# Three of the thirteen products of a gated recurrence made by GpSimd instead of VectorE, with the forget gates in PSUM

## What was changed

Rows 4, 6 and 8 of the first batch are copied by ScalarE from PSUM to SBUF, GpSimd multiplies them with the key vector, and VectorE's scan reads the result. The first batch's forget gates are written back to PSUM bank 2, where their projection lay, and stay there until its last scan; the replicated rows go round three banks instead of four. The second batch keeps its gates in SBUF and its products on VectorE.

```diff
-                return (n + 3) % 4 if kind == "rep" else (7, 4)[n % 2]
+                return (3, 0, 1)[n % 3] if kind == "rep" else (7, 4)[n % 2]
...
+        TAKEN = (4, 6, 8)
+        def taken_row(n):
+            return (og, osq, orr)[TAKEN.index(n)][:]
+        def used_count(b, n):
+            return sum(i not in TAKEN for i in range(NR if b else n + 1)) + (n + 1 if b else 0)
+        def forget(b):
+            return fgt[:] if b else PS[:, FIRST_BANKS["zf"], :]
...
+                if kind == "rep" and not b and n in TAKEN:
+                    return "rep_moved", TAKEN.index(n) + 1
-                return ("rep_used", NR * b + n + 1) if kind == "rep" else ("m_ready", state_read(b, n))
+                return ("rep_used", used_count(b, n)) if kind == "rep" else ("m_ready", state_read(b, n))
+            if item == "zf" and not b:
+                return "kv_ready", DH
...
 # ScalarE
+            def taken_copy(i):
+                act.wait_ge(s["rep_ready"], TAKEN[i] + 1)
+                copy(taken_row(TAKEN[i]), PS[:, front_bank(0, ("rep", TAKEN[i])), :], "rep_moved")
...
-                step(A(fgt[:], bank["zf"], ACT.Sigmoid, bias=delta_col), "f_ready")
+                step(A(forget(b), bank["zf"], ACT.Sigmoid, bias=delta_col), "f_ready")
                 act.wait_ge(s["gh_ready"], b + 1)
                 copy(gateh, bank["gh"][0:DH, :], "ghc_ready")
...
+                if not b:
+                    taken_copy(0)
                 act.wait_ge(s["g2_ready"], b + 1)
...
             right_sides(0)
+            taken_copy(1)
             act.wait_ge(s["ld_late"], 16 * N_LATE)
...
             copy(vx.rearrange("p k b n -> p (k b n)"), PS[:, 5, :], "vx_sb")
+            taken_copy(2)
             context_keys(range(2))
...
 # GpSimd
+            def taken_product(i):
+                pool.wait_ge(s["rep_moved"], i + 1)
+                pool.wait_ge(s["kvec_ready"], 1)
+                row = taken_row(TAKEN[i])
+                Gp.tensor_tensor(row, (kc if TAKEN[i] < NK else kbeta)[:], row, ALU.mult).then_inc(s["taken_ready"], 1)
+            taken_product(0)
             pool.wait_ge(s["ld_late"], 16 * N_LATE)
...
             step(last, "w3_ready")
+            taken_product(1)
...
             step(Gp.tensor_tensor(rcL[:], rcomb[:], f(rcH[:]), ALU.subtract), "rc_ready")
+            taken_product(2)
...
 # VectorE
-                dve.wait_ge(s["rep_used"], NR * b + n + 1)
+                if b or n not in TAKEN:
+                    dve.wait_ge(s["rep_used"], used_count(b, n))
+                else:
+                    dve.wait_ge(s["taken_ready"], TAKEN.index(n) + 1)
+                    added = taken_row(n)
...
-                emit(V.tensor_tensor_scan(Akk[:, n, :] if n < NK else Akv[:, n - NK, :], fgt[:], added, 0.0,
+                emit(V.tensor_tensor_scan(Akk[:, n, :] if n < NK else Akv[:, n - NK, :], forget(b), added, 0.0,
...
-                        product(b, n + 1, places[(n + 1) % 3])
+                        if n + 1 not in TAKEN:
+                            product(b, n + 1, places[(n + 1) % 3])
```

More of the change, by code:

```diff
@@ L204, in decoder_layer @@
         f_ready gate_ready qt_ready qsq_ready qcp_ready kinv_ready qinv_ready kvec_ready qss_ready kd_ready
-        rep_ready rep_used rep_sb eliminated zeros_ready kk_ready tr_ready m_ready solved qsT_ready okv_ready oT_ready og_ready
+        rep_ready rep_used rep_moved taken_ready rep_sb eliminated zeros_ready kk_ready tr_ready m_ready solved qsT_ready okv_ready oT_ready og_ready
         ogsq_ready ogms_ready ogr_ready attn_ready attny_ready stats_ready rstd_ready last_stats last_rstd x1_ready x1T_ready x1T_sb
@@ L821, in _ @@
             x2_transposes(0)
-            pe.wait_ge(s["rep_used"], 2 * NR)
+            pe.wait_ge(s["rep_used"], used_count(1, NR - 1))
             pe.wait_ge(s["m_ready"], 2 * NM)
@@ L959, in right_sides @@
                 else:
-                    act.wait_ge(s["rep_used"], NR + KEPT + 5)
+                    act.wait_ge(s["rep_used"], used_count(1, KEPT + 4))
                     copy(dst, qtok.rearrange("p (g i) -> p i g", i=DH), "act_chain")
```

## The program it belongs to

```python
# first of three sublayers; b=2 batches, n=512 tokens, h=16 heads of dh=8
q, k, v = x @ Wq, x @ Wk, x @ Wv              # as b, n, h, dh; q and k L2-normalised
log_f = log_sigmoid(x @ Wf + delta); beta = sigmoid(x @ Wbet)
def step(h_kk, h_kv):                          # over the tokens
    bkt = beta * kt
    h_kk = exp(log_f) * h_kk + outer(bkt, kt)  # 8 x 8 a head
    h_kv = exp(log_f) * h_kv + outer(bkt, vt)
    ot = solve(h_kk + diag(lamb), qt) @ h_kv   # 30 steps of conjugate gradients
out = rms_norm(o * gate) @ Wo
# then cross-attention, then a mixture of 16 experts, each with a residual and a layer norm
```

## Where the time went without the edit

| what | value |
|---|---|
| time, median of 3 runs | 385.86 us (384.03 to 386.95) |
| the profiled execution: its time, its span | 384.23 us, 382.5 us |
| busy share PE, DVE, ACT, POOL | 89%, 80%, 61%, 44% |
| the chain that ended last: PE, DVE, ACT, POOL | 70%, 17%, 8%, 1% |
| granted TensorE clock, mean | 0.961 |

### One profiled run, no edit

The page is one execution under the profiler, slowest core; times in us unless marked ns, Lnnn a source line. Parts: engine busy times, 40 slices in busy tenths (PEclk is TensorE's granted clock), DMA queues, the critical chain, the costliest instruction groups (busy, mean ns, idle before and its releaser), DMA issues.

```text
span 382.5 us, 5340 instructions
## 1 busy us (share of the span) xinstructions
PE 339.5 (89%) x1712; PEld 241.7 (63%) x1712; DVE 304.5 (80%) x558; ACT 234.3 (61%) x416; POOL 167.4 (44%) x178
## 2 busy tenths in 40 slices
PE   8996644877979789999999998899899999999994
PEld 4353111233533558999777898459798888888874
DVE  3799999877999889999868787464586688888865
ACT  3574559325348475565378526674775878777864
POOL 4920876700500005343315189405557896345413
PEclk9999565899999999999999999999999999999998
DMA  6000000000310001131113234103323222332222
GB/s 196 31 0 3 0 0 1 0 0 3 110 56 0 2 0 53 59 108 59 56 57 123 99 110 170 54 2 110 112 82 88 83 81 86 110 111 76 65 55 57
DMA packets 19180, 23.59 MB, mean 62 GB/s; under 512 B 6696, under 2 KB 8640, under 8 KB 19152
## 3 DMA queue, kind: packets, MB, share of 16 engines
q1 hardware_dynamic: 19152, 23.25, 19.3%
HBM read 22.68 MB, written 0.56 MB: 61 GB/s over the span
## 4 chain that ended last, share of the span: by engine, by line
PE 70%; DVE 17%; ACT 8%; issue 3%; POOL 1%; ACTq 0%; DVEq 0%; POOLq 0%
PE PS L714 14%; PE PS L700 7%; PE PS L701 7%; PE PS L702 7%; PE PS L732 3%; PE PS L733 3%; PE PS L734 3%; PE PS L491 3%; DVE PS L1316 3%; PE PS L575 2%; PE PS L588 2%; DVE nmx L1528 2%; PE PS L554 2%; PE PS L542 2%; PE PS L581 2%
## 5 line engine op out<-in xcount | busy, mean ns | idle before, releaser
L1266 POOL TENSOR_TENSOR w1H<-wrep,onesq 128x512 fp32r<-128x512 f32 x32 | 41.5, 1297 | 165.5 <-PE PS L702 118.6
L1055 ACT ACTIVATE hid<-PS,b_sb 128x512 f32<-128x512 f32 x72 | 48.6, 687 | 46.1 <-PE PS L702 45.6
L714 PEld LDWEIGHTS PS<-wrep,hid 128*128 128x128 f32 x544 | 70.6, 191 | 6.5 <-issue 1.7
L714 PE MATMUL PS<-wrep,hid 128*128 128x128 f32 x544 | 71.7, 275 | 0.4 <-ACT hid L1055 0.4
L700 PE MATMUL PS<-x2H,w1H 128*128 128x512 f32 x126 | 55.2, 438 | 0.2 <-ACT hid L1055 0.2
L701 PE MATMUL PS<-x2L,w1H 128*128 128x512 f32 x126 | 49.5, 393 | 0.0
L702 PE MATMUL PS<-x2H,w1L 128*128 128x512 f32 x126 | 49.5, 392 | 0.0
L1730 DVE TENSOR_TENSOR OsbR<-PS,hidR 128x512 fp32r<-128x512 f32 x56 | 38.7, 691 | 12.8 <-ACT hidR L1069 11.1
L1065 ACT ACTIVATE PS<-PS,b_sb 128x512 f32<-128x512 f32 x56 | 37.1, 662 | 16.9 <-PE PS L702 12.8
L1268 POOL TENSOR_TENSOR w1L<-wrep,w1H 128x512 fp32r<-128x512 f32 x32 | 41.8, 1308 | 2.5
L491 PE MATMUL PS<-xT_sb,wrep 128*128 128x512 f32 x52 | 28.7, 659 | 8.7 <-ACT PS L895 5.1
(11 more groups left out here) (304 smaller groups left out, 704.0 us busy)
## 6 DMA issues: line engine op xcount, KB each, us to landing
wrep<-in_w1T SPq DMA_DIRECT2D x32, 256.0 KB, 2.8
wrep<-in_w2T SPq DMA_DIRECT2D x18, 256.0 KB, 2.6
gateT<-gate_rows SPq DMA_DIRECT2D x14, 256.0 KB, 3.2
Akk<-in_w2T SPq DMA_DIRECT2D x4, 256.0 KB, 3.8
Akv<-in_w2T SPq DMA_DIRECT2D x4, 256.0 KB, 3.9
M<-in_w2T SPq DMA_DIRECT2D x4, 256.0 KB, 3.6
xT_sb<-in_xT SPq DMA_DIRECT2D x2, 256.0 KB, 2.8
x_sb<-in_xTok SPq DMA_DIRECT2D x1, 512.0 KB
```

What stands on the lines that cost most here:

```text
L714: last = mm(PS[:, y_bank(u), t * P:(t + 1) * P], hid[:, u % 2, c, t * P:(t + 1) * P], w2_sb[:, u % 2, c, :], start=(c == 0), stop=(c == FC ...
L1055: A(hid[:, u % 2, c, :], PS[:, h_bank(b, n), :], ACT.Gelu, bias=b1_sb[:, u % 2, c:c + 1]).then_inc(s["gelu_ready"], 1)
L1266: Gp.tensor_tensor(chunks(w1H), chunks(w1_sb), bc(onesq[:], 1, FC), ALU.mult).then_inc(wh_ready[k], 1)
```

## On the chip

Slower: a run takes 0.67% more time than it did.

| what | before | after |
|---|---|---|
| median, 20 runs each | 385.47 us (383.96 to 386.95) | 387.06 us (386.16 to 390.13) |
| ratio of times | | 1.0067 (95%: 1.0049 to 1.0085), +2.6 us (1.9 to 3.3) |
| the profiled execution: time, span | 384.23 us, 382.5 us | 388.46 us, 386.7 us |

A forecast was written before the change was run, and what follows sets the result against it. The prediction took the chain through TensorE and ScalarE into row 10 to bound the first batch's recurrences. Delays of about 0.6, 0.3 and 0.1 us made 385.9 + 1.0 = 386.9; it predicted 386.6 us, range 383.8 to 388.4.

The forecast's parts named there:

- VectorE saves 0.50 us a product: First batch's products and scans on VectorE: each of three products taken away saves 1.71 - 1.21 = 0.50 us, 1.5 us in all.
- ScalarE's copy of row 6 on the chain: ScalarE's second copy, between the right sides and the regularisation, on the chain into row 10: about 0.6 us later.
- The bank given to the gates: PSUM banks of the replicated rows: with one bank fewer, rows 3 and 4 wait for the product before, about 0.3 us.
- The copy of row 8: ScalarE's third copy, after the context values: adds about 0.1 us to row 10's delay.
- The sum of 1.0 us: Row 10 comes 1.0 us later, at about 31.2 us; the last scan ends at about 37.7 us.
- GpSimd in time: GpSimd has time for a product of about 1.3 us before each scan that needs it.
- the slower outcome that the forecast named: GpSimd's products beside VectorE's scans take twice 1.3 us, all three scans wait: 3 x 1.3 us more, 390.8 us.
- 1.5 + 0.6 us would come off: Case that row 10 does not hold the chain: 1.5 + 0.6 us less, 383.8 us.
- elimination starts behind it and passes this on: Elimination, behind the last scan, starts later and passes the 1.0 us on: 385.9 + 1.0 = 386.9 us.
- The main term: Wait for row 10 in the first batch's recurrences: the row comes 1.0 us later, and so does the last scan's end.

## Looking back

### Why the prediction was right on the sign and short on the size

The forecast was no gain: three VectorE products less, but all ahead of a wait for row 10, which would come later; 386.6 us. The measured median is 387.06 us, 1.6 us above the 385.47 us of before; by the ratio of all runs, 1.0067 (1.0049 to 1.0085), the kernel became 2.6 us slower.

**The main cause.** The kernel is slower because row 10 came later. Its replication (TensorE writes each of the thirteen rows into PSUM for VectorE's product), made behind ScalarE's work, set the end of the recurrences before (VectorE stood 0.62 us for it) and after (2.26 us for row 9 and 1.23 us for row 10). The change took 3 x 0.58 us from VectorE ahead of that point, where it only lengthened the wait, and brought row 10 later: from the first product to the end of the last scan took 24.29 us instead of 23.10, 1.19 us more. Put alone into the old kernel, a delay of this size cost 1.4 us (0.6 to 2.1) of time, about half of the 2.6 us; the rest is open. The two parts of the delay were isolated. With gates in PSUM and three banks alone the stretch grew by 0.48 us. With ScalarE's copy of row 6 moved off the chain, behind the regularisation, it fell by 0.63 us from 24.29. And with rows 8 to 11 replicated earlier, and row 8 copied earlier, the stretch with the moved products was 21.22 us, against 22.37 us with all products on VectorE in the same order: only there did the change give back time, 1.15 us. That version took 0.9973 (0.9949 to 0.9996) of the kernel before.

**Step by step.** That VectorE saves 0.50 us a product: it was 0.58 us, as a scan followed a scan after 1.13 us instead of 1.71. ScalarE's copy of row 6 on the chain, 0.6 us: 0.63. The bank given to the gates, 0.3 us: 0.48. The copy of row 8, 0.1 us: what is left of 1.19 is 0.1, and one group of context-key matmuls behind that copy takes 1.48 us instead of 1.39. The sum of 1.0 us was 1.19. GpSimd in time, 1.3 us a product: 1.26 to 1.27 us, and none held a scan, so the slower outcome that the forecast named, GpSimd at twice its time holding three scans, 390.8 us, did not come. That 1.5 + 0.6 us would come off if row 10 did not hold the chain: in the earlier order of rows the stretch was 1.88 us shorter than before, and the time about 1.0 us.

**The step that failed** is "elimination starts behind it and passes this on", the last step of the sum: the recurrence's 1.0 us was carried to the end of the kernel unchanged. More arrived than was passed on. The delay put alone into the old kernel, by idle matmuls of 1.2 us (stretch 24.35 us), cost 1.4 us (0.6 to 2.1); the change cost 2.6 us (1.9 to 3.3). The change thus cost more than its 1.19 us; whether it also cost more than the delay alone is not settled, as the two intervals overlap. Two things are seen behind the recurrence. At the second step of the elimination, which VectorE and GpSimd share, VectorE stands 0.64 to 0.66 us in the three kernels traced with the moved products and 0.23 to 0.25 us in the five without. GpSimd's two long instructions ahead of it took 2.55 to 2.56 us each before and after, and its result was there 0.51 us before VectorE began (0.09 us before the change); VectorE then waited for nothing that the profile shows. Why is open; in these three traces, and only there, an 8-KB transfer of instructions comes just behind this point instead of ahead of the first step. The other part seen is a half-clock stretch at the score maxima, worth 1.23 us where it was measured; it stands in the traces of all three kernels with the moved products and in none of the five without, but that is one trace of each, and the 20 runs after spread from 386.16 to 390.13 us. It is not shown that the change brings it about rather than chance.

The main term, then, was found and slightly under-sized; what the change costs further down was left out of the sum.

### What to carry to other kernels

Before work is taken from the engine that looks busiest, find the last wait of its stage that another engine ends: work removed ahead of it turns into waiting, and every copy or bank that pays for the removal adds to the wait if it lies on that engine's chain (0.63 and 0.48 us here). Here the products paid only when the rows that VectorE waited for were replicated earlier, so change the order first, then offload. And place such copies where the copying engine already waits: behind the regularisation ScalarE stood 0.87 us, and with the 0.6-us copy moved there row 10 came as if there were no copy.

### What the runs showed of the hardware

GpSimd was freer beside scans whose gates lie in PSUM. Before, with gates and row in SBUF, a GpSimd sum of one element a partition that fell beside a scan took 1.11 us and ended with it (17.73 and 17.74 us), and two GpSimd copies of 384 elements took 1.97 us together. After, the same two copies, across two scans, took 1.07 us, and 1.07 us too with gates in PSUM and three banks alone; a product of 512 elements across two scans took 1.26 us. GpSimd's timeline before, VectorE's scan beside the sum, the copies before, and the copies after:

```profile
16.62 1.11 POOL L1211 TENSOR_TENSOR lamb<-lamb,softtmp 128x1 f32<-128x1 f32 x1
```
```profile
16.53 1.21 DVE L1370 TENSOR_TENSOR_SCAN Akk<-fgt,x 128x512 f32<-128x512 f32 x1
```
```profile
17.79 1.97 POOL L1214 COPY w<-xw_sb 128x384 f32<-128x384 f32 x2
```
```profile
18.64 1.07 POOL L1249 COPY w<-xw_sb 128x384 f32<-128x384 f32 x2
```

The Trainium skill, page "SBUF — State Buffer", section "Who interferes with whom", states that a VectorE instruction with two SBUF inputs contends with a GpSimd instruction that reads SBUF, and one with at most one SBUF input, outside the 2-port modes, does not. These rows agree with it: 1.97 us with two SBUF inputs in the scan, 1.07 us with one.

TensorE's granted clock fell to half for a short stretch after an idle time that in other traces left it alone. At the score maxima TensorE stood 1.78 us in all eight traces; in three the clock then fell for about 3 us to 1.2 GHz, in five it stayed at 2.4 GHz. After 2.21 us ahead of the transposes it was 0.50 over 25 to 31 us, after 1.52 us at that place it stayed at 1.00. What decides between them no run here shows.
